# Quantised attention heads: the exponent step moves from VectorE to ScalarE, the weight cast from ScalarE to GpSimd

### What is the reference?

```python
x_int = x_int - jnp.max(x_int, axis=-1, keepdims=True)
x_int = x_int + _floor_ste(x_int / 2.0) - _floor_ste(x_int / 16.0)
x0 = jax.lax.stop_gradient(jnp.floor(-1.0 / sf))
x_int = jnp.maximum(x_int, n * x0)
q = _floor_ste(x_int / x0)
r = x_int - x0 * q
exp_int = jnp.clip(_floor_ste((r / 2.0 - x0) * jnp.exp2(n - q)), 0.0, None)
esum = jnp.minimum(jnp.sum(exp_int, axis=-1, keepdims=True), 2.0 ** 31 - 1.0)
factor = _floor_ste((2.0 ** 31 - 1.0) / esum)
exp_int = _floor_ste(exp_int * factor / 2.0 ** (31 - output_bit + 1))
```

### Which lines change?

ScalarE writes `power` (the integer `-q * 2^23 + (142 << 23)`) right after the halves, where VectorE wrote it at the end of `rest`; VectorE's `floors` waits for it through a new semaphore. GpSimd, which had only a memset in this stage, casts the top bytes of `whole` to `sm`, where ScalarE did so as the last operation of its round.

```diff
         @block.gpsimd
         def _(pool):
             nc.gpsimd.memset(qk8[:], 0.0).then_inc(cleared, 1)
+            for b in range(NB):
+                pool.wait_ge(floored, b + 1)
+                pool.wait_ge(smt_ready, b)
+                nc.gpsimd.tensor_copy(flat(sm), top_byte(whole)).then_inc(sm_ready, 1)
...
-            def weights(b):
-                act.wait_ge(floored, b + 1)
-                act.wait_ge(smt_ready, b)
-                nc.scalar.activation(flat(sm), top_byte(whole), ACT.Copy).then_inc(sm_ready, 1)
+            def powers(b):
+                act.wait_ge(rest_ready, b + 1)
+                nc.scalar.activation(flat(power), flat(quot), ACT.Copy, bias=float((127 + 15) << 23),
+                                     scale=-float(1 << 23)).then_inc(powered, 1)
...
                 halves(b)
+                powers(b)
                 if b + 1 < NB:
                     grids(b + 1)
...
-                weights(b)
...
                 nc.vector.scalar_tensor_tensor(fx, flat(quot), z.neg_x0[:, 0:1], fx, ALU.mult, ALU.add)\
                     .then_inc(rest_ready, 1)
-                c.step(nc.vector.tensor_scalar(flat(power), flat(quot), -float(1 << 23), float((127 + 15) << 23),
-                                               ALU.mult, ALU.add))
...
             def floors(b):
                 v.wait_ge(halved, b + 1)
+                v.wait_ge(powered, b + 1)
```

More of the change, by code:

```diff
@@ L3075, in quant_heads_stage @@
         names = ("cleared taken qkt_ready qkt_copied sc_ready max_ready x_ready grids_ready clipped scaled_ready "
-                 "rest_ready halved floored sm_ready smt_ready smt_copied ctx_ready ctx_kept dve").split()
+                 "rest_ready halved floored powered sm_ready smt_ready smt_copied ctx_ready ctx_kept dve").split()
         (cleared, taken, qkt_ready, qkt_copied, sc_ready, max_ready, x_ready, grids_ready, clipped, scaled_ready,
-         rest_ready, halved, floored, sm_ready, smt_ready, smt_copied, ctx_ready, ctx_kept, dve) = (
+         rest_ready, halved, floored, powered, sm_ready, smt_ready, smt_copied, ctx_ready, ctx_kept, dve) = (
              s.sem(n) for n in names)
```

### Where does the old version spend its time?

How to read it: one execution, slowest core, us unless ns; L and a number is a source line. 1 busy time by engine, 2 the same in 40 slices (tenths; PEclk the granted TensorE clock), 3 DMA queues, 4 the chain that set the end, 5 groups by cost and what they waited for, 6 DMA issues and landing times. The chain is left out here.

```text
span 3238.7 us, 39043 instructions
## 1 busy us (share of the span) xinstructions
PE 2370.2 (73%) x12622; PEld 1434.6 (44%) x12622; DVE 2291.2 (71%) x5875; ACT 1589.1 (49%) x2942; POOL 1039.8 (32%) x574
## 2 busy tenths in 40 slices
PE   5879985789888876899831112889889788774467
PEld 4746662334334334599621111422222366664445
DVE  5753344898989997211379998788888699999531
ACT  3232114666665653111217774777878645665211
POOL 2000003888888984577200000000000034333032
PEclk9979996999999998899955555899999899997678
DMA  2230001222222223311100001234435400000231
GB/s 56 36 122 1 1 25 75 80 103 105 84 100 98 88 102 78 128 40 40 62 0 1 0 1 37 96 124 148 145 118 190 145 1 2 1 1 1 96 116 58
DMA packets 86726, 219.12 MB, mean 68 GB/s; under 512 B 35773, under 2 KB 53403, under 8 KB 76955
## 3 DMA queue, kind: packets, MB, share of 16 engines
q1 hardware_dynamic: 80380, 204.38, 18.6%
q0 software_dynamic: 6144, 12.25, 1.2%
HBM read 199.46 MB, written 25.03 MB: 69 GB/s over the span
## 5 line engine op out<-in xcount | busy, mean ns | idle before, releaser
L2520 DVE TENSOR_TENSOR_SCAN mam_st<-mam_da,mam_st 128x512 f32<-128x512 f32 x384 | 441.1, 1204 | 39.8 <-ACT mam_da L2460 36.1
L2288 POOL TENSOR_TENSOR mam_st<-mam_du,mam_b_rows 128x1536 f32<-128x1536 f32 x128 | 441.5, 3450 | 82.2 <-PE mam_ysum L2358 58.3
L2358 PE MATMUL mam_ysum<-mam_st,held_ident 128*128 128x512 f32 x768 | 364.9, 613 | 0.0
L1907 ACT ACTIVATE codw_hp<-cod_up,cod_b 128x512 f32<-128x512 f32 x512 | 316.7, 703 | 83.5 <-PE cod_up L1767 83.3
L2460 ACT ACTIVATE mam_da<-mam_delta,mamw_decay 128x508 f32<-128x508 f32 x384 | 251.6, 681 | 178.6 <-DVE mam_st L2520 143.5
L2659 POOL TENSOR_TENSOR att_probs<-att_se,att_neg 128x1536 f32<-128x1536 f32 x15 | 51.6, 3441 | 780.0 <-DVE att_neg L2885 780.0
L2358 PEld LDWEIGHTS mam_ysum<-mam_st,held_ident 128*128 128x128 f32 x768 | 150.9, 198 | 153.8 <-issue 150.5
L2885 DVE MATCH_REPLACE8 att_neg<-att_top,att_neg 128x128 f32<-128x128 f32 x768 | 201.1, 275 | 0.0
L704 DVE SCALAR_TENSOR_TENSOR held_h<-x_dn,held_gate,held_h 128x192 f32<-128x192 f32 x256 | 89.1, 411 | 154.5 <-PE x_dn L666 152.8
L2049 DVE TENSOR_TENSOR codw_hp<-codw_hp,cod_gate 128x512 f32<-128x512 f32 x256 | 164.1, 685 | 46.4 <-ACT codw_hp L1907 45.9
L1767 PE MATMUL cod_up<-cod_zr,cod_w1r 96*128 96x512 bf16 x512 | 180.1, 391 | 11.1 <-ACT codw_hp L1907 9.3
(11 more groups left out here) (579 smaller groups left out, 5400.2 us busy)
## 6 DMA issues: line engine op xcount, KB each, us to landing
codw_wide_gates<-gate_scratch SPq DMA_DIRECT2D x128, 512.0 KB, 3.9
mam_b_rows<-b_scratch SPq DMA_DIRECT2D x32, 1024.0 KB
mam_c_rows<-b_scratch SPq DMA_DIRECT2D x32, 1024.0 KB, 4.6
slot_scratch<-in_slot_fresh SPq DMA_DIRECT2D x2, 3860.0 KB
sw_w<-in_L_w SPq DMA_DIRECT2D x1, 6144.0 KB, 18.7
grw_w<-in_L_w SPq DMA_DIRECT2D x1, 5376.0 KB, 41.5
grw_w<-in_L_w SPq DMA_DIRECT2D x1, 4608.0 KB
sw_w<-in_L_w SPq DMA_DIRECT2D x1, 4608.0 KB, 33.9
```

Of the source, the lines that this page charges most:

```text
L1907: nc.scalar.activation(hp[step % HOLD][:, j, :], up[u % BANKS][:], ACT.Gelu_apprx_tanh, bias=b1[:, sub * HT + f:sub * HT + f + 1]).then_in ...
L2288: nc.gpsimd.tensor_tensor(st[it % N_ST][:], du[r % 2][:], along(b_rows[:, p % RING, n % PIECE, :], 1, [P, MC, MT]), ALU.mult)\
L2358: last = nc.tensor.matmul(ysum[:, c, :], m.ident[:], st[it % N_ST][:, c, :], start=False, stop=(it % DS == DS - 1))
L2520: nc.vector.tensor_tensor_scan(fs, fa, fs, 0.0, ALU.mult, ALU.add).then_inc(scanned, 1)
```

### How long did it take before?

| | before |
|---|---|
| median of three runs (3239.47 to 3247.4) | 3239.84 us |
| the profiled execution's own time | 3240.52 us |
| its span in the trace | 3238.7 us |
| VectorE (DVE) busy in the whole program | 2291.2 us, 71% |
| ScalarE (ACT) busy | 1589.1 us, 49% |
| GpSimd (POOL) busy | 1039.8 us, 32% |
| start of `whole` in two successive rounds | 1771.29 and 1788.53 us |

### What was predicted before the run?

VectorE was taken to bound the stage. Late exponents, 9 to 11 us over all rounds, plus 1 to 2 us for GpSimd's cast gave a forecast of 3251.5 us, range 3246 to 3263 us.

### Faster or slower?

Slower: a run takes 0.92% more time than it did.

The changed kernel takes 3273.72 us (median of four runs, 3271.88 to 3276.9), the kernel before 3239.66 us in the same comparison. The medians lie 34.1 us apart, 1.05%. The ratio estimated from the single runs, which is not the quotient of these two medians, is 1.0092, with a 95% interval of 1.008 to 1.0104: 26 to 34 us slower, a small change but well clear of the noise.

What follows compares the result with a forecast made beforehand.

Steps and rivals of the forecast that it cites:

- The exponents would be late: Product with the powers on VectorE: starts 0.4 to 0.6 us later per middle round; 9 to 11 us more over all rounds.
- Freeing ScalarE of the cast would bring nothing back: End of ScalarE's round: the weight cast frees 1.48 us, but ScalarE then waits for the next clip, so no gain.
- The cast on GpSimd would be off the path: GpSimd's weight cast: 1467 ns, not due for some 10 us; 1 to 2 us added for byte source and running beside VectorE.
- The rival of the forecast: ScalarE finishes exponents within the 8-bit step; VectorE keeps 0.95 us in 14 rounds, some 13 us: 3227 us; faster 0.04.

### Why was the prediction wrong?

The main cause of the slowdown is a collision of GpSimd's cast with VectorE's clip, 16.3 us of the stage's 26.7 us. With the cast moved to GpSimd alone the stage grew from 293.6 to 309.9 us. With both parts kept and the cast started just behind the clip, it shrank from 320.3 to 304.2 us. The second cause, which was forecast, is the late exponents: moved alone, they lengthened the stage by 10.4 us.

**The exponents would be late: right, and right in size.** The forecast was that ScalarE can't finish them before VectorE has done its 8-bit steps, that the 0.95 us taken from VectorE would turn into a longer wait, and that the sum would be 9 to 11 us. With the exponents moved alone the stage grew by 10.4 us. A middle round grew from 17.24 to 17.77 us, 0.53 us where 0.4 to 0.6 was forecast, and each of the last two rounds by 1.37 us, where 1.3 to 1.5 was forecast. The wait showed as 1.57 us, longer than the 1.4 us forecast; its net cost was in the range. In the trace ScalarE started the two operations that VectorE waits for, the halves and the exponents, 1.46 us apart, and both were done 3.2 us after the step that released them. VectorE has only about 1.9 us of other work for that time.

**Freeing ScalarE of the cast would bring nothing back: right.** With the exponents on ScalarE, the wait for them summed to 28.2 us with the cast on ScalarE and to 28.4 us with it on GpSimd, and the stage took 304.0 us with the cast on ScalarE and 304.2 us with it on GpSimd out of the clip's way.

**The cast on GpSimd would be off the path, at 1 to 2 us in all for its byte source and its running beside VectorE: wrong, and this is the step that failed.** The term was 16.3 us, and no measured row stood behind the 1 to 2 us. The sum took GpSimd's 1467 ns for a copy, which was right for the cast alone (1.47 us in the last round), and saw correctly that the weights aren't urgent: in the kernel before, TensorE was done turning them at 1776.08 us, and ScalarE copied the turned weights out only at 1785.21 us. What it didn't ask is which VectorE instructions stand beside the cast. The cast starts as `whole` ends, and so does the next round's clip. While the first clip step runs, with two tensors out of SBUF (the on-chip memory of these tensors), for 1.76 us, the cast makes next to no headway: it ends 1.32 us after that step's end, where 1.47 us is its whole length alone. The second clip step starts while the cast is still at it and takes 2.10 us in place of 1.02 us. That happens in 15 of the 16 rounds: 15 times 1.08 us is 16.2 us. The cast's own delay is harmless, but its delay pushes it into the second clip step, and that one is on the path. With this term at its measured size the sum would have been 3239.8 + 10.4 + 16.3 = 3266.5 us; the rest of the way to 3273.7 us lies outside the stage.

The Trainium skill, "SBUF — State Buffer", section "Who interferes with whom", has a rule for this: a VectorE instruction with two inputs from SBUF contends with a GpSimd instruction that reads SBUF, as does one that uses both ports for a single tensor, "Whoever issues first gets the shared pair for the whole instruction", and a VectorE instruction with at most one SBUF input outside those modes doesn't contend. The traces agree: the first clip step (issued 0.03 us ahead of the cast) held the cast and kept its 1.76 us; the cast then held the second clip step (2.10 against 1.02 us); the reduction out of PSUM (the memory that TensorE writes to), beside the same cast, kept its 1.75 us. That the second clip step uses both ports is not seen directly; it went through its elements in 1.02 us, where the first took 1.76 us. Nor is the wait clean to the last tenth: end to end the three operations would take 4.25 us, and they took 3.90 us. No run varied the clip steps themselves, so that the cast costs by what stands beside it is shown, and that the ports are the reason is the rule of the Trainium skill, with which the times agree.

**The rival of the forecast, a faster kernel at 3227 us,** needed the exponents to be ready within the 8-bit steps. In the trace they ended at 1775.78 us (1774.22 + 1.56), with the 8-bit steps over at 1774.36 us: 1.4 us too late.

**What stays open.** The late exponents (10.4 us) and the collision (16.3 us) make up the stage's 26.7 us; the medians differ by 34.1 us. The other 7 us lie outside the stage, in code that the change doesn't touch. In the profiled pair they were 9.4 us. Of these, 4.3 us stood ahead of the stage. Of six kernels, three began it at 1689.4 to 1690.4 us and three at 1694.3 to 1695.2 us: with the cast alone on GpSimd it began at 1690.0, with the exponents alone moved at 1694.3, and the kernel that differed from the changed one only in the width of the cast's source began it at 1689.4 against 1694.7 us. The kernel before itself ranged from 3239.33 to 3251.6 us in 19 runs. So the microseconds ahead of the stage are tied to neither part of the change, as far as these single profiles tell.

The other 5.1 us stood behind the stage, 3.3 us of them in one stretch at the end of the last attention block. It took 23.60 us at a mean granted clock of 0.89 in the kernel before and 26.92 us at 0.60 in the changed one, where TensorE stood mostly at the lower of its two levels, 1.2 GHz. The three kernels with both parts of the change all took 26.9 to 27.0 us there, at 0.60; with the exponents alone moved it was 23.60 us at 0.76, with the cast alone 23.61 us at 0.89. Each of these is a single profiled execution. Whether the change brings the lower clock about, say by the time at which the stretch begins, no run here settles.

### What carries over to other kernels?

Before work is moved to GpSimd, look in the timeline for the VectorE instructions that will run beside it. Here one with two tensors from SBUF held up the GpSimd cast, and a fast one over a single tensor in SBUF was then held up by it, though the moved result wasn't needed for long. If it has slack, look for another neighbour; here one more wait, which started the cast beside a reduction out of PSUM, took back 16 us. And a step moved off the busiest engine gains nothing unless the engine that takes it can deliver before the busiest one comes to need it: compare the two chains from their common release, not the busy shares.

### What did the runs show of the hardware?

A GpSimd cast of 128x1536 elements to bfloat16 takes 1.47 us alone and 3.05 us beside the two clip steps, whether it reads one byte of each four or all four (47.3 us busy over 16 casts in both kernels). The cost on VectorE isn't spread over what runs beside the cast: the first clip step lost nothing (1.76 us in every kernel), and the second lost 1.08 us. Beside a reduction out of PSUM neither engine lost anything (1.47 us and 1.75 us).
